# Spectral block and feed-forward on one core: one work list that interleaves them, and W transforms on 64x64 tiles

### What is the reference?

```python
def conv(x):                                   # x: (4, 64, 64, 384) f32, already normalised over C
    xf = jnp.fft.rfft2(x, axes=(1, 2), norm='ortho')          # W, then H
    xr, xi = split(xf, 8 blocks of 48 channels)
    o1r = gelu(xr @ w1[0] - xi @ w1[1] + b1[0]);  o1i = gelu(xi @ w1[0] + xr @ w1[1] + b1[1])
    o2r = o1r @ w2[0] - o1i @ w2[1] + b2[0];      o2i = o1i @ w2[0] + o1r @ w2[1] + b2[1]
    return irfft2(softshrink(o2r, 0.01) + 1j * softshrink(o2i, 0.01))

x = x + conv(_ln_c(x))
t = x as (16384, 384) tokens
t = t + gelu(_ln_t(t) @ in_weight.T + in_bias) @ out_weight.T   # hidden 1536
```

### Which lines change?

All engines walk one list of work items. The prologue now transforms the first image's eight batches only and runs its eight groups, with two column buffers, part of the first columns loaded ahead of the last batches, and the w_in transposes, w_out's split and the magnitudes placed between items. The spectral work of image b (eight W transforms, then its groups) is spread evenly over the free half steps of the slots of image b-1; each item knows which item held its bank before. The shuffle of a column group goes in four parts as they are ready, into one buffer instead of two. `wdft` and `iw` issue four matmuls of 64x64 at four tile positions for two 128-row tiles; `ihdft` uses pairs of 64-row tiles; `shrink` is one VectorE operation of 128x384 in place of four of 64x192, because z keeps real and imaginary parts side by side.

```diff
...
-SIDE = (
-    ([(HD, 0)], [(HD, 1)]),
-    ([(HD, 2)], [(HD, 3)]),
...
+def chain(s, groups):
+
+    def on(kind, lag, part):
+        g = s - lag
+        return [(kind, groups[g], part)] if 0 <= g < len(groups) else []
+
+    def ny(kind, lag, part):
+        g = s - lag
+        return [(kind, groups[g] // PER_IMG, part)] if 0 <= g < len(groups) and nyq(groups[g]) else []
+
+    return (on(IH, 3, 0) + on(VS, 3, 0) + on(LO, 2, 2) + on(HD, 0, 0) + on(IH, 3, 1) + on(VS, 3, 1) + on(LO, 2, 3)
+            + on(HD, 0, 1) + on(L2, 2, 0) + on(L2, 2, 1) + on(L1, 1, 0) + on(L1, 1, 1) + on(HD, 0, 2) + on(LO, 1, 0)
+            + on(L2, 2, 2) + on(LO, 1, 1) + on(L2, 2, 3) + on(HD, 0, 3) + ny(NHD, 0, 0) + on(L1, 1, 2) + on(L1, 1, 3)
+            + ny(NL1, 1, 0) + ny(NL2, 2, 0) + ny(NL2, 2, 1) + ny(NLO, 1, 0))
+
+
+def prologue():
+    out = [(XL, n, 0) for n in range(XBUF)]
+    out += [(ST, 0, 0), (ST, 1, 0), (NM, 0, 0), (ST, 2, 0), (NM, 1, 0)]
+    for n in range(PER_IMG):
+        if n + XBUF < PER_IMG:
+            out += [(XL, n + XBUF, 0)]
+        out += [(WD, n, 0), (WD, n, 1)]
+        if n + 3 < PER_IMG:
+            out += [(ST, n + 3, 0)]
+        if n + 2 < PER_IMG:
+            out += [(NM, n + 2, 0)]
+        if n == 5:
+            out += [(SW, 0, 0)]
+        if n == PER_IMG - 1:
+            out += [(CLH, 0, 0), (SS, 0, 0)]
+        out += [(YS, n, 0)]
+    out += [(CL, 0, 0), (CL, 1, 0), (WL, 0, 0), (WOL, 0, 0)]
+    groups = list(range(PER_IMG))
+    extra = {1: [(MG, i, 0) for i in range(4)], 2: [(MG, i, 0) for i in range(4, 8)], 3: [(SC, 0, 0)]}
+    split_at = {}
+    for s in range(len(groups) + 3):
+        if 1 <= s and s + 1 < len(groups):
+            out += [(CL, s + 1, 0)]
+        items = chain(s, groups)
+        spare = list(extra.get(s, []))
+        if 4 <= s < 10:
+            spare += [(WO, i, 0) for i in range((s - 4) * 6, (s - 3) * 6)]
+        if s >= 8:
+            spare += [(WT, i, 0) for i in range((s - 8) * 3, (s - 7) * 3)]
+        if s == 8:
+            spare += [(X3, 0, 0)]
+        if s == 10:
+            spare = [(VLH, 0, 0)] + spare
+        n = len(items)
+        cut = [round((i + 1) * n / (len(spare) + 1)) for i in range(len(spare))]
+        k = 0
+        for i in range(n + 1):
+            while k < len(spare) and cut[k] == i:
+                out += [spare[k]]
+                k += 1
+            out += items[i:i + 1]
+    out += [(VL, 0, 0), (IW, 0, 0), (IW, 0, 1), (AG, 0, 0), (NX, 0, 0), (XH, 0, 0)]
+    return out
...
+def image_work(b):
+
+    n0 = b * PER_IMG
+    out = [(XL, n0, 0), (XL, n0 + 1, 0), (GAP, 0, 2), (ST, n0, 0), (GAP, 0, 1), (NM, n0, 0), (GAP, 0, 1)]
+    for i in range(PER_IMG):
+        n, rest = n0 + i, PER_IMG - 1 - i
+        out += [(WD, n, 0)]
+        if i > 0:
+            out += [(YS, n - 1, 0)]
+        if rest > 0:
+            out += [(ST, n + 1, 0)]
+        if rest > 1:
+            out += [(XL, n + 2, 0)]
+        out += [(WD, n, 1)]
+        if rest > 0:
+            out += [(NM, n + 1, 0)]
+    out += [(GAP, 0, 1), (YS, n0 + PER_IMG - 1, 0), (CL, n0, 0), (GAP, 0, 4)]
+    groups = list(range(n0, n0 + PER_IMG))
+    for s in range(len(groups) + 3):
+        for item in chain(s, groups):
+            out += [item]
+            if item[0] == (NHD if nyq(n0 + s) else HD) and item[1] in (n0 + s, b) and (item[0] == NHD or item[2] == 3):
+                if s + 1 < len(groups):
+                    out += [(CL, n0 + s + 1, 0)]
+    return out
...
+    out = {}
+    if n >= 1:
+        out[2, 0] = [(OUT, n - 1, 0)]
+    if nxt < NBATCH:
+        out[4 if nxt % PER_IMG == 0 else 0, 0] = [(VL, nxt, 0)]
+        out[3, 0] = [(X3, nxt, 0)]
+        out[5, 0] = [(IW, nxt, 0)]
+        out[6, 0] = [(IW, nxt, 1)]
+        out[7, 1] = [(AG, nxt, 0)]
+        out[8, 1] = [(NX, nxt, 0)]
+        out[9, 0] = [(XH, nxt, 0)]
+    return out
+
+
+SPANS = {1: ((0, 0), (7, 4)), 2: ((7, 8), (15, 4)), 3: ((15, 8), (23, 4))}
+
+
+def slots():
+    at = {(n, m, half): [] for n in range(NBATCH) for m in range(MT) for half in range(2)}
+    for n in range(NBATCH):
+        for (m, half), items in fixed(n).items():
+            at[n, m, half] += items
+    for b, (first, last) in SPANS.items():
+        free = [k for k in sorted(at) if first <= (k[0], 2 * k[1] + k[2]) < last and not any(i[0] == IW for i in at[k])]
+        todo = image_work(b)
+        total = sum(i[2] if i[0] == GAP else uses(i[0]) * (i[0] in ON_PE) for i in todo)
+        done = 0
+        for item in todo:
+            pos = free[min(done * len(free) // total, len(free) - 1)]
+            if item[0] == GAP:
+                done += item[2]
+                continue
+            at[pos] += [item]
+            if item[0] in ON_PE:
+                done += uses(item[0])
+    return at
...
+            def load_cols(g, early):
+
+                k = slice(g * UG, (g + 1) * UG)
+                if early:
+                    sp.wait_ge(y_stored[0], y_stores(PER_IMG - 2))
+                    sp.wait_ge(y_stored[1], y_stores(PER_IMG - 3))
+                    for r in range(2):
+                        rows = slice(r * H, r * H + EARLY_H)
+                        sp.dma_start(cols_of(g)[rows], Y_cols[rows, k, :]).then_inc(cols_in[0], DMA)
+                    return
+                if nyq(g):
+                    for p in range(2):
+                        sp.wait_ge(y_stored[p], y_stores(g + PER_IMG - 2 + p))
+                if g == 0:
+                    for r in range(2):
+                        rows = slice(r * H + EARLY_H, (r + 1) * H)
+                        sp.dma_start(cols_of(g)[rows], Y_cols[rows, k, :]).then_inc(cols_in[0], DMA)
+                    return
+                held = g - 2 if g < PER_IMG else g - 1
+                if held >= 0:
+                    sp.wait_ge(hdft_done, (held + 1) * CCH)
+                    if nyq(held):
+                        sp.wait_ge(nyq_hdft_done, held // PER_IMG + 1)
...
             def shrink(g, q, bk):
-                m, hb = q // 2, q % 2
-                ps = bk[:, 0:4 * PAIR].rearrange("p (n k) -> p n k", n=4)
-                above = relu[:, q % 2]
-                if q == 0 and (not isinstance(g, int) or g >= 1):
-                    dve.wait_ge(ihdft_done, g * UG)
+                hb, m = q // 2, q % 2
+                if g >= 1 and hb == 0:
+                    dve.wait_ge(ihdft_done, (g - 1) * UG + 2 * m + 2)
                 dve.wait_ge(relu_done, g * 4 + q + 1)
-                for du in range(2):
-                    f = slice(du * H, (du + 1) * H)
-                    for r in range(2):
-                        o = slice(r * BS, (r + 1) * BS)
-                        dst = z[r * H:(r + 1) * H, 2 * m + du, hb * 4 * BS:(hb + 1) * 4 * BS]
-                        dve.scalar_tensor_tensor(dst.rearrange("p (n c) -> p n c", n=4), ps[f, :, o], lam[f, 0:1],
-                                                 above[f, :, o], ALU.add, ALU.min).then_inc(shrunk, 1)
+                dve.scalar_tensor_tensor(z[:, m, hb * 4 * PAIR:(hb + 1) * 4 * PAIR], bk[:, 0:4 * PAIR], lam[:, 0:1],
+                                         relu[:, q % 2], ALU.add, ALU.min).then_inc(shrunk, 1)
...
-            def wdft(n, t, p, bk):
-                pe.wait_ge(s1_norm, n * TPB + t + 1)
-                pe.matmul(bk[:, 0:C], w_fwd, x1n[:, p, t], start=True, stop=True).then_inc(wdft_done, 1)
-
+            def halves(banks, mat, src, done):
+
+                for th in range(2):
+                    for h2 in range(2):
+                        rows, to = slice(h2 * HT, (h2 + 1) * HT), slice(th * HT, (th + 1) * HT)
+                        pe.matmul(banks[h2][to, 0:C], mat[rows, rows], src(th, h2)[rows], start=True, stop=True,
+                                  tile_position=(h2 * HT, th * HT)).then_inc(done, 1)
+
+            def wdft(n, j, banks):
+                pe.wait_ge(s1_norm, n * TPB + 3 + j)
+                halves(banks, w_fwd, lambda th, h2: x1n[:, n % 2, 2 * th + j], wdft_done)
...
-            def ihdft(g, u, bk):
-
-                if u == 0:
-                    pe.wait_ge(shrunk, (g + 1) * 16)
-                both = u == 0 and nyq(g)
-                mm = pe.matmul(bk[:, 0:C], h_inv_dc if both else h_inv, z[:, u], start=True, stop=not both)
+            def ihdft(g, m, banks):
+
+                pe.wait_ge(shrunk, g * 4 + 3 + m)
+                z4 = z[:, m].rearrange("p (n r c) -> p r n c", n=NB, r=2)
+                both = m == 0 and nyq(g)
+                for r in range(2):
+                    for du in range(2):
+                        rows = slice(du * H, (du + 1) * H)
+                        mat = h_inv_dc if both and du == 0 else h_inv
+                        last = r == 1 and not (both and du == 0)
+                        mm = pe.matmul(banks[du][:, 0:C].rearrange("p (n c) -> p n c", n=NB), mat[rows, r], z4[rows, r],
+                                       start=r == 0, stop=last, tile_position=(du * H, 0))
```

(242 more changed lines are left out.)

963 lines of the change are left out of this document (363 added, 600 removed).

### What did one profiled run look like?

The page is one execution under the profiler, slowest core; times in us unless marked ns, Lnnn a source line. Parts: engine busy times, 40 slices in busy tenths (PEclk is TensorE's granted clock), DMA queues, the critical chain, the costliest instruction groups (busy, mean ns, idle before and its releaser), DMA issues.

```text
span 2245.6 us, 32774 instructions
## 1 busy us (share of the span) xinstructions
PE 2072.2 (92%) x12956; PEld 1207.2 (54%) x12956; DVE 1334.9 (59%) x2762; ACT 863.2 (38%) x1403; POOL 172.9 (8%) x307
## 2 busy tenths in 40 slices
PE   4577779999999999999999999999999999999999
PEld 2355545555555555555555555555555555555554
DVE  5677765665566565566566555566656645445543
ACT  5547544444443444443444343333333322222221
POOL 2223510000000000000000000000000000000000
PEclk8778879999999999999999999999999999999999
DMA  7756643345553425553433433433333232222230
GB/s 233 221 150 198 186 107 94 81 111 127 127 127 79 106 74 127 127 127 80 116 86 100 113 102 99 99 85 72 84 99 90 65 85 71 71 57 57 57 71 29
DMA packets 263277, 235.35 MB, mean 105 GB/s; under 512 B 120522, under 2 KB 254798, under 8 KB 263124
## 3 DMA queue, kind: packets, MB, share of 16 engines
q1 hardware_dynamic: 257920, 226.15, 39.2%
q10 hardware_dynamic: 5204, 7.11, 1.1%
HBM read 106.60 MB, written 75.50 MB: 81 GB/s over the span
## 4 chain that ended last, share of the span: by engine, by line
PE 59%; DVE 17%; DMA 10%; SPq 7%; issue 4%; ACT 3%; POOL 1%; ACTq 0%; DVEq 0%
PE bank L1196 24%; PE bank L1207 21%; PE bank L1056 8%; DVE z L694 5%; DMA l1in<-gf 4%; PE bank L1182 4%; SPq L338 3%; DMA region_in<-x3s 3%; DMA cols<-spectrum_w 2%; SPq L411 2%; PE bank L1112 2%; DVE region_out L777 2%; DVE region_out L775 1%; SPq L362 1%; DVE y L603 1%
## 5 line engine op out<-in xcount | busy, mean ns | idle before, releaser
L1207 PE MATMUL bank<-wout_hi,region_out 128*128 128x384 f16 x3072 | 811.3, 326 | 0.0
L1196 PE MATMUL bank<-region_in,win_hi 128*128 128x512 f16 x2304 | 689.8, 381 | 24.6 <-DMA region_in<-x3s 24.6
L1031 ACT ACTIVATE region_out<-bank,bin_sb,down 128x512 f32<-128x512 f32 x384 | 298.2, 776 | 807.9 <-PE bank L1196 807.9
L1207 PE MATMUL bank<-wout_lo,region_out 128*128 128x384 f16 x1536 | 500.6, 326 | 0.0
L1196 PE MATMUL bank<-region_in,win_lo 128*128 128x512 f16 x1152 | 439.0, 381 | 0.0
L1207 PEld LDWEIGHTS bank<-wout_hi,region_out 128*128 128x128 f16 x3072 | 300.3, 98 | 210.0
L775 DVE TENSOR_SCALAR region_out<-region_out,up 128x512 f16<-128x512 f32 x384 | 185.0, 482 | 308.7 <-ACT region_out L1031 306.4
L1196 PEld LDWEIGHTS bank<-region_in,win_hi 128*128 128x128 f16 x2304 | 218.9, 98 | 271.0 <-DMA region_in<-x3s 32.4
L777 DVE SCALAR_TENSOR_TENSOR region_out<-region_out,up 128x512 f16<-128x512 f32 x384 | 288.5, 751 | 13.7
L694 DVE SCALAR_TENSOR_TENSOR z<-bank,lam,relu 64x192 f32<-64x192 f32 x512 | 212.6, 415 | 24.3 <-ACT relu L924 10.7
L663 DVE SCALAR_TENSOR_TENSOR gf<-bank,gf 96x512 f16<-96x512 f32 x128 | 87.5, 684 | 227.3 <-ACT gf L904 227.2
(11 more groups left out here) (90 smaller groups left out, 1609.3 us busy)
## 6 DMA issues: line engine op xcount, KB each, us to landing
x<-x_dram SPq DMA_DIRECT2D x36, 768.0 KB, 5.5
cols<-spectrum_w SPq DMA_DIRECT2D x32, 768.0 KB, 7.1
l1in<-gf SPq DMA_DIRECT2D x128, 192.0 KB, 3.9
inverse_h<-y SPq DMA_DIRECT2D x32, 768.0 KB, 4.4
region_in<-inverse_h SPq DMA_DIRECT2D x128, 192.0 KB, 5.1
out_dram<-x SPq DMA_DIRECT2D x32, 768.0 KB, 5.2
x1t<-x_dram SPq DMA_DIRECT2D x28, 768.0 KB, 7.3
spectrum_w<-y SPq DMA_DIRECT2D x92, 192.0 KB, 3.3
```

What stands on the lines that cost most here:

```text
L1031: act.activation(h32[m % HBUF], bank[m % 2][:, 0:NT], ACT.Gelu, bias=bin_sb[:, m:m + 1], scale=down[:, 0:1]).then_inc(gelu_done, 1)
L1196: mm = pe.matmul(bank[m % 2][:, 0:NT].rearrange("p (t n) -> p t n", t=TPB), w[:, k, hid], xa[:, s, :, k], start=(i == 0), stop=(i == last))
L1207: mm = pe.matmul(bank[2 + t][:, 0:C], h16[m % HBUF][:, s, t * P:(t + 1) * P], w[:, m], start=(m == 0 and part == 0), stop=(m == MT - 1 and ...
```

### How fast was the old version?

| | before |
|---|---|
| median of 3 runs | 2237.26 us (2236.16 to 2243.4) |
| profiled execution, its span | 2247.49 us, 2245.6 us |
| TensorE busy | 2072.2 us (92%) |
| VectorE busy | 1334.9 us (59%) |
| ScalarE busy | 863.2 us (38%) |
| GpSimd busy | 172.9 us (8%) |
| moved by DMA | 235.35 MB, mean 105 GB/s |

### What was predicted before the run?

TensorE was taken to bound the kernel from the first slot on, with nothing full before. Prologue 230 plus slots 1899 gave 2129 us of span, 116 less than before, so about 2122 us off the median, range 2075 to 2175.

### Faster or slower?

New time over old: 1.040, so slower.

| | before | after |
|---|---|---|
| median | 2237.67 us (2236.16 to 2243.4) | 2330.64 us (2329.52 to 2331.06) |
| ratio to before | | 1.040 (1.038 to 1.043) |
| start of the first slot | 317.3 us | 227.4 us |
| slots, to the end of the span | 1928.3 us | 2101.2 us |
| mean granted clock, whole execution | 0.967 | 0.944 |

A forecast was written before the change was run, and what follows sets the result against it.

The forecast's parts named there:

- the prologue: Before the first slot: 66 + 128 + 36 = 230 us expected, 87 less than before.
- The reason given for the slow old prologue: Old prologue, 76 to 273 us: each of nine 22 us steps waits 5 to 8 us for the one column buffer.
- work put into the slots costs there only its time at full clock: Slots: work moved from the prologue adds only full-clock time, +13 us for one group, +15 for ten forward batches.
- changes of tile shape and new waits in the slots: Slots: changing between tile shapes and some new waits add 10 us, a guess.
- the tiles: W transforms: four 64x64 tiles at once halve a batch's 3 us, -67 us over 14 forward and 31 inverse batches.
- The named way to the other side: W transforms: 64x64 tiles take turns, each batch doubles to 6 us, about 2370 us; slower in all: 0.05.
- 1899 were forecast: Slots: 1928 us before, +13 group, -67 tiles, +15 moved batches, +10 shape changes and waits.

### Why was the prediction wrong?

**The outcome and its main cause.** The change made the kernel slower, 2330.6 us against 2237.7. The prologue became 90 us shorter and the slots 173 us longer. The main cause of the longer slots is the order of the one work list: it leaves too little time between an item and the one that needs it, so TensorE, which takes the items in order, waits in the middle of the feed-forward. With only the order altered (x load, statistics, normalise and columns load earlier, two empty uses per batch in the W phase) the same kernel took 2191.4 us, 139 us less, and was 2.2% faster than the kernel before (1.9 to 2.4%). Of the 173 us in the slots this takes back 136.

**Right in the sum: the prologue.** The forecast was a first group at 66 us, 128 us for eight groups at 16 each, 36 us from there to the first slot, 230 in all. Measured: the first group at 63.9 us, a further group's first H transform every 14.8 us (the eighth at 167.7), so 119 for eight, and some 45 to the first slot at 227.4, no less than in the kernel before (44.3). Two of the three terms are off by 9 us in opposite directions, and that the sum is right within 3 is in part luck. The reason given for the slow old prologue, 5 to 8 us of waiting for the columns in each of nine steps, took the length of the loads for idle time: from 80 to 273 us TensorE itself waited for columns five times, 10.2 us in all.

**Wrong: "work put into the slots costs there only its time at full clock".** This is the step that failed. The forecast allowed 10 us, a guess, for changes of tile shape and new waits in the slots. The trace shows 166 us of idle TensorE in the slots instead of 61, of which 71 in 23 waits for ScalarE's normalise and 58 in 15 waits for the columns. The step took TensorE's load, which the slots can hold, for the whole question, and did not follow a piece through its chain:

- The normalise of a batch stands directly ahead of its W transform in the list. In the kernel before, the normalise came three up projections ahead of the first W item. With one W item between them the kernel took 2285.7 us, 45 less, and well over half of the waits had moved to VectorE's evacuation of the W items, behind a late x load.
- The load of the next columns stands on the issuing queue behind shuffles that wait for an older group's layer 1, and behind whatever else falls between. With H transforms spread over the whole slot, the next group needs the buffer soon after; in the old table the H transforms stood in the first two of twelve steps of a slot, and the next group's first one came a slot later. At one place in the changed kernel the load went out 13 us after the buffer was free: 2.6 us for the layer 1, 5.1 for issuing eight shuffle DMAs and 4.9 for two transposes. With the load ahead of the last shuffle the kernel took 2303.5 us, 27 less. With the x load, statistics and normalise earlier and two empty uses per batch, it took 2265.5 us, and moving the columns load ahead of the third shuffle as well brought a further 74.

**Wrong by omission: the clock.** The forecast counted waits by their length. In the slots the granted clock fell from 1.00 to 0.96, and TensorE's busy time rose by 67 us, where the items moved, at full clock, should have left it between the same and 15 less: 14 forward and 31 inverse W batches 1 us cheaper each, ten forward ones more at 1.6, one group more at 13, and up to 0.11 us more behind each item of tiles. That leaves some 65 to 80 us to the lower clock, an estimate; 0.04 missing in the mean of a clock of two levels is 8% of 2101 us at half speed, which loses at most half of that, 84 us. So waits cost some 1.6 to 1.8 times their length. When the waits were taken out, idle time fell by 91 us and busy time, with the same work, by 46, so 1.5 times.

**Mis-sized: the tiles.** Half the time of a W batch, 1.5 of 3 us, was to be saved. At full clock an item of two 128-row tiles takes 0.81 us in place of 1.29 or 1.30, so 1.6 us in place of 2.6 per batch, with some 0.2 more on the matmuls behind. The saving on the 45 batches is then 35 to 45 us and not 67. The rows gave 3.3 and 3.8 us per batch, not 3, and they count 0.81 us for each 128-row tile, where the next instruction starts after 0.65; the higher figure also has the prologue's lower clock in it. Against whole matmuls the tiles were worth 24 us in the changed kernel. The named way to the other side, tiles that take turns and 2370 us, came near the time by luck: the tiles run together.

**What stays open.** The kernel with the list reordered has slots of 1965 us where 1899 were forecast. It still has 76 us of idle and a clock of 0.99. The part of the shuffle now being sixteen DMA issues of 0.6 us per group, 10 us of queue time in place of the 3 us for four issues before, was not tried by itself. Half of these issues can stand ahead of a late load, so it shares in the cause; how much of the waits fewer issues would have spared in the list as it was is not shown.

### What carries over to other kernels?

When work moves from a stage that waits into one that is full, the engine's load says what it costs at best; for each piece, count the list positions between producer and consumer, in microseconds, against the chain between them (load, statistics, normalise, or queue wait, issue, landing). An in-order issuing queue needs the same look: a load that is ready goes no earlier than the waits and the issues ahead of it. And price a wait in the middle of full matmul work with what the clock loses behind it.

### What was not expected of the hardware?

Three things. The clock: in the changed kernel nine up matmuls took 3.75 us behind some of the waits, against 1.95 to 2.05 in full stretches, and this made the waits cost 1.5 to 1.8 times their length. The tiles: four 64x64 f32 matmuls of 384 columns took 0.81 us together, 0.63 and not half of two whole ones (1.29 us), with 0.11 us more on the matmuls behind. And room in the list may be a common good: with 16 empty uses per image and earlier loads in the W phase the waits there went down, but the waits for columns rose from 58.2 to 73.7 us; that the empty uses were the reason is not shown by itself.
